# A gated cross-attention block with an FFN: scores and transposed probabilities share four PSUM banks, heads and projections share the other four, the rows are written out without a loop, and the fills stand in another order

## The chip, the core and the metric

The kernel runs on one core of a Trainium2 chip. The core's engines are TensorE (PE; its weight loads are listed as PEld), VectorE (DVE), ScalarE (ACT), GpSimd (POOL) and SyncE (SP, which here issues every DMA). Each works through its own list of instructions in order, and they wait for each other by semaphores. The metric is the device time of one execution in microseconds (us), less is better; for a version it is the median of several runs. A profile is of one execution.

## What is computed

`x` has 16 rows of a batch, 256 tokens of 256 channels each; every row has a context of 77 tokens.

```python
x = x + tanh(g_xattn) * xattn(layernorm(x), ctx)     # 8 heads of 64, keys and values of 256 + 77 = 333 tokens
x = x + tanh(g_ffn)   * ffn(layernorm(x))            # 256 -> 1024 -> 256, exact gelu

# xattn: lat = LN(latents)*w+b, med = LN(ctx)*w+b; q = lat@Wq; k, v = [lat; med]@Wkv
sim = einsum('bhid,bhjd->bhij', q, k) * sqrt(64)
out = softmax(sim) @ v            # then the heads side by side @ Wo
# ffn: both weights are quantised to 8 bits and carry a LoRA part of rank 16
```

All is float32. The kernel splits each factor of a matmul into a high and a low part (`_hi`, `_lo`, both fp32r) and sums several products of the parts.

## The kernel before

**Units and steps.** A row of the batch (`b`, 0 to 15) has 8 heads times 2 halves of 128 tokens, that is 16 units of attention; step `s` of a row begins unit `s`. "Row" below is such a row of the batch, and `n` counts units over all rows. One unit passes over the engines like this:

- PE, `scores` (L850): two matmuls into `s_ps`, of which there are two banks in turn.
- DVE, reduce (L668): the maximum of the scores, negated. ACT, exp (L764): reads `s_ps`, writes `probs` and the sums. DVE: reciprocal (L678) and scaling (L680) of `probs`, which ends with `p_ready`.
- PE, `transposes` (L858), one step later, at the end of step `s+1`: three transposes of `probs` into `pt_ps`, two banks in turn.
- ACT (L788) copies the high part `pt_hi`; one step later DVE subtracts (L610) for `pt_lo` and gives `pt_split`.
- PE, `values` (L872), in every even step: the output of the head of units `s-4` and `s-3` into `o_ps`, one bank. ACT copies it out in two instructions (`ot_minor` L792, `ot_hi` L793); in the next step DVE subtracts for `ot_lo` (L610 again) and gives `o_split`, which the next `values` and `WO` wait for.

**Fills.** Between `scores` and `transposes` a step of PE holds the work that the table `FILL` (L53 to L70) lists for it: parts of the projections of other rows. A second number in an entry tells the row: +1 the next, 0 this one, -1 the one before, -2 the one before that. `LN`, `XT`, `XS` are the layer norm, the transposes and the split of the next row's input; `K` (4 parts), `Q` (2), `V` (3, the last of 77 tokens) its projections; `WO` (2 halves of 128 tokens) the output projection after head 7; `YT` the transposes of the FFN's input; `FC` (4 parts) the first FFN matmul with gelu; `PJ` (for each half 4 parts, all in one bank) the second one. On DVE and ACT a step is: reduce or exp, what is left over from the step before, reciprocal and scaling, and then the evacuation of the fills in the order of the table (`lo_of` L586 for Q, K, V and YT; `residual` L646 to L651 for a half of WO, with the statistics of its layer norm; `finish` L658 for a half of PJ). POOL does the layer norms, `y` (L522) among them, and splits what the gelu gives (L547, L549).

**Banks.** PSUM has eight banks: two `s_ps`, two `pt_ps`, one `o_ps`, three `g_ps`. `with_banks` (L101) gives the fills of a row the three `g_ps` in turn, the longest unused first. PE waits in `take` until whoever read a bank last has given `g_free`. For FC it is POOL that gives it (L545), once ACT's gelu of that part is done, and POOL does so in order with its splits.

**Rows.** `run_iterations` (L140) writes out rows -1 (the first projections), 0 and 1, runs rows 2 to 13 as six passes of a loop over two rows, and writes out rows 14 to 17 (the last two hold what is left of the FFN). After row 1 and at the end of each pass `rebase` (L134) takes the counts of an engine's semaphores back by one instruction for each. `plan`, `units` and `left_over` tell the steps what there is to do.

```python
def values(v_parity, head):
    if head == 0:
        settle_stages("V")
    if head >= 1:
        pe.wait_ge(o_split, tok.due(o_split))
```

**A detail of the ends.** In row 0 the FFN weights are quantised and transposed beside the attention; DVE and POOL set the pace there.

## Time and profile before

| what | value |
|---|---|
| three runs | 887.62, 896.21, 896.74 us; median 896.21 |
| the profiled execution | 894.12 us, of which the span is 892.3 us |
| busy in the span | PE 756.3 (85%), PEld 702.1 (79%), DVE 623.3 (70%), ACT 565.5 (63%), POOL 265.0 (30%) |
| mean granted clock of TensorE | 0.952 of 2.4 GHz |

Busy time counts an instruction from its start to its end; matmuls overlap in the array, and their ends are modelled, so a busy PE is not yet a full PE. The views used below: the list of waits tells which engine and line waited for which, in total, how often, and the longest; the timeline gives single instructions in order of time, with start and duration in us and in brackets the idle time ahead of one and what ended it; the table of stretches gives the busy time of an engine, the granted clock and the traffic in a stretch of time. "issue" is idle time in which an engine waited for nothing that the profile shows.

### The profile page before, as it was taken

The numbers are of one execution on the slowest core, as the hardware profiler recorded it, in microseconds if no ns is written. First come the engines' busy times: TensorE is split into PE (matmuls) and PEld (weight loads), VectorE is DVE, ScalarE is ACT, GpSimd is POOL, SyncE is SP. The second block draws the span as 40 slices with busy tenths as digits, with TensorE's granted clock in tenths as the row PEclk, the third lists the DMA queues.
The fourth block names the chain that finished last, engine by engine and source line by source line (L and its number), as shares of the span: only waits on it lengthen the run. The fifth ranks groups of instructions, "written<-read, shape, count | busy, mean of one in ns | idle before, by whom it ended". The sixth has DMA issues, their size and how long they took to land.

```text
span 892.3 us, 15851 instructions
## 1 busy us (share of the span) xinstructions
PE 756.3 (85%) x5378; PEld 702.1 (79%) x5378; DVE 623.3 (70%) x1713; ACT 565.5 (63%) x1437; POOL 265.0 (30%) x426
## 2 busy tenths in 40 slices
PE   4438979898989889899889889898988989899876
PEld 3325868787988888798888888787988888888776
DVE  4467976869577676868777676859587676858650
ACT  3214657677675757577676767677675858586732
POOL 2034233151223333141333333151313333230513
PEclk9755989999999999999999999999999999999999
DMA  7600431506043331605243342507052433416000
GB/s 224 158 0 0 106 79 46 145 7 173 23 112 77 94 101 38 157 6 145 49 105 84 92 102 53 141 6 172 22 125 66 107 84 81 114 31 151 19 7 18
DMA packets 76214, 74.09 MB, mean 83 GB/s; under 512 B 10917, under 2 KB 75142, under 8 KB 76182
## 3 DMA queue, kind: packets, MB, share of 16 engines
q1 hardware_dynamic: 76182, 73.69, 32.7%
q8 instruction: 17, 0.28, 0.1%
q14 instruction: 15, 0.12, 0.0%
HBM read 14.02 MB, written 4.19 MB: 20 GB/s over the span
## 4 chain that ended last, share of the span: by engine, by line
DVE 43%; PE 22%; ACT 22%; issue 7%; POOL 2%; DMA 1%; SPq 1%; POOLq 0%; ACTq 0%; DVEq 0%
DVE neg_max L668 9%; ACT probs L764 9%; DVE probs L680 7%; PE g_ps L825 5%; DVE pt_lo L610 4%; PE g_ps L827 4%; PE g_ps L826 4%; DVE ot_lo L610 4%; DVE inv_sums L678 3%; ACT h L771 3%; DVE v L586 3%; ACT xt L751 3%; PE o_ps L872 2%; DVE k_stage L586 2%; ACT L764 2%
## 5 line engine op out<-in xcount | busy, mean ns | idle before, releaser
L764 ACT ACTIVATE probs<-s_ps,neg_max 128x333 f32<-128x333 f32 x256 | 138.3, 540 | 185.5 <-DVE neg_max L668 181.6
L668 DVE TENSOR_REDUCE neg_max<-s_ps 128x1 f32<-128x333 f32 x256 | 126.1, 492 | 80.9 <-PE s_ps L850 80.8
L788 ACT ACTIVATE pt_hi<-pt_ps 128x384 fp32r<-128x384 f32 x256 | 124.8, 488 | 65.2 <-PE pt_ps L858 65.2
L858 PE MATMUL pt_ps<-ident,probs 128*128 128x128 f32 (+1 forms) x768 | 132.2, 282 | 33.2 <-DVE probs L680 33.0
L850 PE MATMUL s_ps<-k_full,q_full 128*128 128x334 f32 x512 | 135.7, 348 | 8.7 <-issue 8.7
L610 DVE TENSOR_TENSOR pt_lo<-pt_ps,pt_hi 128x384 fp32r<-128x384 f32 x256 | 140.2, 548 | 0.7 <-ACT pt_hi L788 0.6
L858 PEld LDWEIGHTS pt_ps<-ident,probs 128*128 128x128 f32 (+1 forms) x768 | 95.0, 147 | 56.6 <-issue 34.7
L680 DVE TENSOR_SCALAR probs<-probs,inv_sums 128x333 f32<-128x333 f32 x256 | 107.5, 420 | 9.0
L872 PE MATMUL o_ps<-pt_hi,v 128*128 128x256 f32 (+1 forms) x384 | 109.9, 315 | 0.7 <-DVE ot_lo L610 0.7
L872 PE MATMUL o_ps<-pt_lo,v 128*128 128x256 f32 (+1 forms) x384 | 99.1, 285 | 0.0
L501 POOL TENSOR_SCALAR neg_mean<-moments 128x3 f32<-128x3 f32 x16 | 3.1, 193 | 297.4 <-DVE moments L639 297.4
L850 PEld LDWEIGHTS s_ps<-k_full,q_full 128*128 128x128 f32 x512 | 81.8, 198 | 10.3 <-issue 10.3
L825 PE MATMUL g_ps<-yt_hi,w_hi 128*128 128x256 f32 x256 | 75.1, 293 | 14.9 <-DVE k_stage L586 7.6
L547 POOL CAST h_hi<-h 128x512 fp32r<-128x512 f32 x64 | 39.1, 611 | 156.5 <-ACT h L771 156.5
L549 POOL TENSOR_TENSOR h_lo<-h,h_hi 128x512 fp32r<-128x512 f32 x64 | 82.2, 1284 | 5.1
L825 PE MATMUL g_ps<-w_hi,h_hi 128*128 128x256 f32 x256 | 74.2, 290 | 5.3 <-POOL h_lo L549 4.5
L678 DVE RECIPROCAL inv_sums<-sums 128x1 f32<-128x1 f32 x256 | 41.2, 161 | 52.9 <-ACT probs L764 50.9
L872 PEld LDWEIGHTS o_ps<-pt_lo,v 128*128 128x128 f32 (+1 forms) x384 | 75.0, 195 | 0.0
L872 PEld LDWEIGHTS o_ps<-pt_hi,v 128*128 128x128 f32 (+1 forms) x384 | 74.2, 193 | 0.9 <-issue 0.9
L827 PE MATMUL g_ps<-w_hi,h_lo 128*128 128x256 f32 x256 | 72.6, 283 | 0.0
L826 PE MATMUL g_ps<-w_lo,h_hi 128*128 128x256 f32 x256 | 72.5, 283 | 0.0
L826 PE MATMUL g_ps<-yt_lo,w_hi 128*128 128x256 f32 x256 | 72.2, 282 | 0.0
(127 smaller groups left out, 2028.2 us busy)
## 6 DMA issues: line engine op xcount, KB each, us to landing
q_full<-q_stage SPq DMA_DIRECT2D x256, 128.0 KB, 3.0
k_full<-k_stage SPq DMA_DIRECT2D x128, 167.0 KB, 3.1
x_in<-in_x SPq DMA_DIRECT2D x16, 256.0 KB
x_res<-in_x SPq DMA_DIRECT2D x16, 256.0 KB, 3.3
out<-rows SPq DMA_DIRECT2D x32, 128.0 KB, 1.7
c_in<-in_ctx SPq DMA_DIRECT2D x16, 77.0 KB
rows<-in_L_xattn_Wkv SPq DMA_DIRECT2D x2, 512.0 KB, 5.5
wfc_in<-in_L_ffn_W_fc SPq DMA_DIRECT2D x1, 1024.0 KB, 8.6
```

What stands on the lines that cost most here:

```text
L549: nc.gpsimd.tensor_tensor(h_hl[1][:, two, :], h[:, two, :], h_hl[0][:, two, :].bitcast(F32), ALU.subtract).then_inc(h_split, 1)
L610: nc.vector.tensor_tensor(lo, source, hi.bitcast(F32), ALU.subtract).then_inc(split_sem, 1)
L668: nc.vector.tensor_reduce(neg_max[:, s % 4:s % 4 + 1], s_ps[s % 2][:, 0:KEYS], AX.X, ALU.max, negate=True).then_inc(max_ready, 1)
L680: nc.vector.tensor_scalar(probs[s % 2][:, :], probs[s % 2][:, :], inv_sums[:, s:s + 1], None, ALU.mult).then_inc(p_ready, 1)
L764: nc.scalar.activation(probs[s % 2][:, :], s_ps[s % 2][:, 0:KEYS], ACT.Exp, bias=neg_max[:, s % 4:s % 4 + 1], accum_out=sums[:, s:s + 1]). ...
L788: nc.scalar.activation(hi, source, ACT.Copy).then_inc(pt_hi_ready, 1)
L825: nc.tensor.matmul(target, sh, mh, start=start, stop=False)
L826: nc.tensor.matmul(target, sh, ml, start=False, stop=False)
L827: return nc.tensor.matmul(target, sl, mh, start=False, stop=stop)
L850: last = nc.tensor.matmul(s_ps[u % 2][:, 0:KP], q_full[:, part, head, t * P:(t + 1) * P], k_full[:, head, :], start=part == 0, stop=part == 1)
L858: last = nc.tensor.transpose(pt_ps[r][0:KROWS[c], c * P:(c + 1) * P], probs[r][:, c * P:c * P + KROWS[c]], ident[:, :])
L872: last = nc.tensor.matmul(o_ps[:, 0:N], stationary, pt_hl[head % 2][part][0:KROWS[c], c, :], start=c == 0 and part == 0, stop=c == KT - 1 ...
```

## The change

- The eight PSUM banks are four `sp_ps` and four `g_ps`. Unit `n` puts its scores into `sp_ps[n % 4]` and, once `probs` is ready, its transposes into the same bank. `o_ps` and its semaphore are gone; the output of a head takes a `g_ps` in turn like any fill (`("O", 0, head)` at the end of the fills of an even step) and frees it by `g_free`.
- In an even step PE waits for `pt_split` once ahead of the scores and once ahead of the values, instead of once in every step ahead of the transposes.
- The loop, `rebase` and the offsets in registers are gone; all 19 rows are written out, and the banks are dealt through all of them in one go.
- `FILL` has a new order, and the last part of V of a row is computed in the row before (so also once ahead of row 0).

```diff
-BANKS = 3
+BANKS, SHARED = 4, 4
 FILL = [
     [("PJ", -2, 0, 0), ("PJ", -2, 0, 1)],
     [("PJ", -2, 0, 2), ("LN", 1)],
-    [("V", 0, 2)],
-    [("PJ", -2, 0, 3), ("WO", -1, 0)],
-    [("WO", -1, 1)],
-    [("XT", 1), ("XS", 1), ("PJ", -2, 1, 0)],
-    [("PJ", -2, 1, 1), ("PJ", -2, 1, 2), ("YT", -1)],
-    [("K", 1, 0), ("PJ", -2, 1, 3)],
+    [("PJ", -2, 0, 3)],
+    [("PJ", -2, 1, 0), ("PJ", -2, 1, 1)],
+    [("WO", -1, 0), ("WO", -1, 1)],
+    [("XT", 1), ("XS", 1), ("PJ", -2, 1, 2)],
+    [("YT", -1), ("PJ", -2, 1, 3)],
+    [("K", 1, 0), ("K", 1, 1)],
     [("FC", -1, 0), ("FC", -1, 1), ("FC", -1, 2), ("FC", -1, 3)],
-    [("K", 1, 1)],
     [("Q", 1, 0)],
     [("V", 1, 0)],
     [("V", 1, 1)],
     [("K", 1, 2)],
     [("K", 1, 3)],
     [("Q", 1, 1)],
+    [("V", 1, 2)],
 ]
...
-def run_iterations(engine, iteration):
-
-    iteration(-1)
-    iteration(0)
-    iteration(1, rebase=True)
-    with engine.Fori(0, (B - 4) // 2) as pair:
-        iteration(2 + 2 * pair, steady=True, parity=0)
-        iteration(3 + 2 * pair, steady=True, parity=1, rebase=True)
-    for b in range(B - 2, B + 2):
-        iteration(b)
...
+    for s, fill in enumerate(steps):
+        head = units(b * STEPS + s)[2]
+        if head is not None:
+            fill.append(("O", 0, head))
+    return steps
+
+
+ROWS = range(-1, B + 2)
+WITH_BANKS = iter(with_banks([fill for b in ROWS for fill in steps_of(b)]))
...
-            def values(v_parity, head):
+            def values(v_parity, head, k):
 
                 if head == 0:
                     settle_stages("V")
-                if head >= 1:
-                    pe.wait_ge(o_split, tok.due(o_split))
+                take(k, "O")
...
-                        pe.wait_ge(o_split, tok.due(o_split))
+                        settle_stages("O")
                     take(k, name)
...
-                    run_scores, run_transposes, head, third = units(b, steady, s)
+                    n = b * STEPS + s
+                    run_scores, run_transposes, head = units(n)
+                    if head is not None:
+                        pe.wait_ge(pt_split, tok.due(pt_split))
                     if run_scores:
-                        scores(s, not steady and b == B - 1)
+                        scores(n, b == B - 1)
                     for item in fill:
...
-                    if third:
+                    if run_transposes:
+                        transposes(n - 1)
+                    if head is not None:
                         pe.wait_ge(pt_split, tok.due(pt_split))
-                    if run_transposes:
-                        transposes((s - 1) % STEPS)
-                    if head is not None:
-                        values(parity if s >= 4 else 1 - parity, head)
+                        values(parity if s >= 4 else 1 - parity, head, OUTPUT_BANK[n])
```

What stands around WO on PE, in a row in the middle of the program. Before, from the last matmuls of its first half on (L858 are the transposes, L850 the scores, L925 the first matmuls of a half):

```order
L826 MATMUL g_ps<-wo_lo,ot_hi 128x256
L827 MATMUL g_ps<-wo_hi,ot_lo 128x256
L858 MATMUL pt_ps<-ident,probs 128x128 x2
L858 MATMUL pt_ps<-ident,probs 77x128
L850 MATMUL s_ps<-k_full,q_full 128x334 x2
L925 MATMUL g_ps<-wo_hi,ot_minor 128x256 x4
L825 MATMUL g_ps<-wo_hi,ot_hi 128x256
```

And in the changed kernel, at the same place (L800, L801 and L799 are the matmuls of L826, L827 and L825, L897 those of L925):

```order
L799 MATMUL g_ps<-wo_hi,ot_hi 128x256
L800 MATMUL g_ps<-wo_lo,ot_hi 128x256
L801 MATMUL g_ps<-wo_hi,ot_lo 128x256
L897 MATMUL g_ps<-wo_hi,ot_minor 128x256 x4
L799 MATMUL g_ps<-wo_hi,ot_hi 128x256
```

The second half follows the first at once; transposes and scores no longer stand between.

The same place on DVE. Before, step 3 from the subtraction of `ot_lo` on, up to the reduce of step 4 (L658 and L659 are `finish`, L646 to L651 `residual`):

```order
L610 TENSOR_TENSOR ot_lo<-o_ps,ot_hi 64x256
L678 RECIPROCAL inv_sums<-sums 128x1
L680 TENSOR_SCALAR probs<-probs,inv_sums 128x333
L658 TENSOR_TENSOR rows<-g_ps,rows 128x256
L659 MEMSET scratch 128x1
L646 TENSOR_TENSOR rows<-g_ps,x_res 128x256
L648 BN_STATS stats<-rows 128x6
L649 BN_STATS stats<-rows 128x6
L651 BN_AGGR moments<-stats 128x2
L668 TENSOR_REDUCE neg_max<-s_ps 128x1
```

In the changed kernel, the end of step 4, from the scaling of `probs` on, up to the reduce of step 5 (L619 to L624 are `residual`, L642 the reduce):

```order
L655 TENSOR_SCALAR probs<-probs,inv_sums 128x333
L619 TENSOR_TENSOR rows<-g_ps,x_res 128x256
L621 BN_STATS stats<-rows 128x6
L622 BN_STATS stats<-rows 128x6
L624 BN_AGGR moments<-stats 128x2
L619 TENSOR_TENSOR rows<-g_ps,x_res 128x256
L621 BN_STATS stats<-rows 128x6
L622 BN_STATS stats<-rows 128x6
L624 BN_AGGR moments<-stats 128x2
L642 TENSOR_REDUCE neg_max<-sp_ps 128x1
```

Both halves of `residual` have moved to the end of step 4, and `finish` of the first half of PJ has left for step 2.

The last place is DVE in step 7, just ahead of FC. Before (L586 is the evacuation of a part of K):

```order
L680 TENSOR_SCALAR probs<-probs,inv_sums 128x333
L586 TENSOR_TENSOR k_stage<-g_ps,k_stage 128x334
L658 TENSOR_TENSOR rows<-g_ps,rows 128x256
L659 MEMSET scratch 128x1
L668 TENSOR_REDUCE neg_max<-s_ps 128x1
```

In the changed kernel, from the end of step 6 on:

```order
L559 TENSOR_TENSOR yt_lo<-g_ps,yt_hi 128x512
L631 TENSOR_TENSOR rows<-g_ps,rows 128x256
L632 MEMSET scratch 128x1
L642 TENSOR_REDUCE neg_max<-sp_ps 128x1
L583 TENSOR_TENSOR pt_lo<-sp_ps,pt_hi 128x3x128
L583 TENSOR_TENSOR ot_lo<-g_ps,ot_hi 64x256
L653 RECIPROCAL inv_sums<-sums 128x1
L655 TENSOR_SCALAR probs<-probs,inv_sums 128x333
L559 TENSOR_TENSOR k_stage<-g_ps,k_stage 128x334 x2
```

`finish` of the second half has moved from step 7 to step 6, and step 7 evacuates two parts of K.

## Rows read from the trace of the kernel before

**Rows 1.** The page, the chain that ended last: shares of the span by engine

```profile
DVE 43%; PE 22%; ACT 22%; issue 7%; POOL 2%; DMA 1%; SPq 1%; POOLq 0%; ACTq 0%; DVEq 0%
```

**Rows 2.** Waits of PE: waiter <- releaser: us in total, times, longest

```profile
PE g_ps L925 <- DVE ot_lo L610: 32.4, 16, 3.0
...
PE s_ps L850 <- issue: 8.7, 7, 1.3
...
PE g_ps L825 <- POOLq L545: 6.5, 14, 0.5
```

**Rows 3.** Timeline, PE, first transposes of step 10 (start, us; [idle <-ended by])

```profile
150.13 0.41 PE L858 MATMUL pt_ps<-ident,probs 128*128 128x128 f32 x2 [0.77 <-DVE probs L680]
...
301.78 0.30 PE L858 MATMUL pt_ps<-ident,probs 128*128 128x128 f32 x1 [0.74 <-DVE probs L680]
...
352.07 0.30 PE L858 MATMUL pt_ps<-ident,probs 128*128 128x128 f32 x1 [0.73 <-DVE probs L680]
...
502.58 0.30 PE L858 MATMUL pt_ps<-ident,probs 128*128 128x128 f32 x1 [0.74 <-DVE probs L680]
...
551.38 0.30 PE L858 MATMUL pt_ps<-ident,probs 128*128 128x128 f32 x1 [0.75 <-DVE probs L680]
...
601.48 0.30 PE L858 MATMUL pt_ps<-ident,probs 128*128 128x128 f32 x1 [0.74 <-DVE probs L680]
...
799.11 0.41 PE L858 MATMUL pt_ps<-ident,probs 128*128 128x128 f32 x2 [0.73 <-DVE probs L680]
```

**Rows 4.** Stretches, PE: from:to, length, PE busy, granted clock, DMA share, GB/s

```profile
271.20:274.61 3.41, 1.36 (x11) 1.00 0.89 204
274.61:278.02 3.41, 3.41 (x18) 0.50 0.20 59
474.40:477.80 3.40, 1.36 (x12) 1.00 0.77 178
```

**Rows 5.** Timeline, DVE, row 9, steps 3 to 5 and 7

```profile
524.98 0.43 DVE L610 TENSOR_TENSOR ot_lo<-o_ps,ot_hi 64x256 fp32r<-64x256 f32 x1
...
527.76 0.42 DVE L646 TENSOR_TENSOR rows<-g_ps,x_res 128x256 f32<-128x256 f32 x1 [1.26 <-PE g_ps L827]
...
530.52 0.42 DVE L646 TENSOR_TENSOR rows<-g_ps,x_res 128x256 f32<-128x256 f32 x1
...
531.62 0.48 DVE L668 TENSOR_REDUCE neg_max<-s_ps 128x1 f32<-128x333 f32 x1
...
540.42 0.51 DVE L586 TENSOR_TENSOR k_stage<-g_ps,k_stage 128x334 fp32r<-128x334 f32 x1
540.85 0.42 DVE L658 TENSOR_TENSOR rows<-g_ps,rows 128x256 f32<-128x256 f32 x1
```

**Rows 6.** Timeline, PE, row 9, steps 3 to 5

```profile
525.47 0.75 PE L925 MATMUL g_ps<-wo_hi,ot_minor 128*128 128x256 f32 x4 [2.27 <-DVE ot_lo L610]
...
527.49 0.49 PE L858 MATMUL pt_ps<-ident,probs 128*128 128x128 f32 x3
...
528.12 0.64 PE L925 MATMUL g_ps<-wo_hi,ot_minor 128*128 128x256 f32 x4
...
531.09 0.47 PE L850 MATMUL s_ps<-k_full,q_full 128*128 128x334 f32 x2
```

**Rows 7.** Timeline, ACT, row 9, the gelus of step 8

```profile
543.66 2.30 ACT L771 ACTIVATE h<-g_ps,bfc 128x256 f32<-128x256 f32 x6
546.34 0.47 ACT L771 ACTIVATE h<-g_ps,bfc 128x256 f32<-128x256 f32 x1 [0.38 <-PE g_ps L827]
```

**Rows 8.** Timeline, POOL, row 9, steps 5, 8 and 9

```profile
531.79 0.19 POOL L515 TENSOR_SCALAR neg_mean<-moments 128x1 f32<-128x1 f32 x1
...
532.99 0.70 POOL L522 TENSOR_SCALAR rows<-rows,neg_mean,rstd 128x256 f32<-128x256 f32 x1
...
546.59 0.61 POOL L547 CAST h_hi<-h 128x512 fp32r<-128x512 f32 x1
...
550.43 0.61 POOL L547 CAST h_hi<-h 128x512 fp32r<-128x512 f32 x1
```

More of the change, by code:

```diff
@@ L435, in iteration @@
                     lay_out_q(1)
-                if steady or b >= 2:
+                if b >= 2:
                     store(b - 2, 0)
-                if not steady and b == -1:
+                if b == -1:
                     load(0)
@@ L575, in _ @@
             nc.vector.memset(moments[:, :, :], 0.0).then_inc(vector_self, 1)
-            for r in range(2):
-                last = nc.vector.memset(pt_ps[r][:, :], 0.0)
+            for bank in sp_ps:
+                last = nc.vector.memset(bank[:, :], 0.0)
             last.then_inc(vector_self, 1)
@@ L756, in affine_xt, with iteration @@
                     act.sem_inc(g_free[k], 1)
-            def iteration(b, steady=False, parity=None, rebase=False):
-                parity = b % 2 if parity is None else parity
-                for s, fill in enumerate(plan(b, steady)):
-                    scores, transposes, head, _ = units(b, steady, s)
+            def iteration(b):
+                parity = b % 2
+                for s, fill in enumerate(PLAN[b]):
+                    n = b * STEPS + s
+                    scores, transposes, head = units(n)
                     if scores:
                         act.wait_ge(max_ready, tok.due(max_ready))
-                        nc.scalar.activation(probs[s % 2][:, :], s_ps[s % 2][:, 0:KEYS], ACT.Exp,
+                        nc.scalar.activation(probs[s % 2][:, :], sp_ps[n % SHARED][:, 0:KEYS], ACT.Exp,
                                              bias=neg_max[:, s % 4:s % 4 + 1], accum_out=sums[:, s:s + 1]).then_inc(exp_ready, 1)
@@ L840, in wait_for_q, with scores @@
                 pe.wait_ge(q_laid_out[g], tok.due(q_laid_out[g], 16 * 8))
-            def scores(u, last_row):
-                head, t = divmod(u, RT)
-                if u == STEPS // 2:
+            def scores(n, last_row):
+                head, t = divmod(n % STEPS, RT)
+                if n % STEPS == STEPS // 2:
                     if last_row:
@@ L871, in values @@
                     for part in range(2):
-                        last = nc.tensor.matmul(o_ps[:, 0:N], stationary, pt_hl[head % 2][part][0:KROWS[c], c, :],
+                        last = nc.tensor.matmul(g_ps[k][:, 0:N], stationary, pt_hl[head % 2][part][0:KROWS[c], c, :],
                                                 start=c == 0 and part == 0, stop=c == KT - 1 and part == 1)
```

168 lines of the change are left out of this document (72 added, 96 removed).

## The prediction

> **What bounds the kernel now.** I read the chain of work that ended last first: DVE 43%, PE and ACT 22% each [rows 1]. So a chain over DVE and ACT sets most of the end, and PE, with by far the most busy time, waits for it or works in its shade. The waits of PE come next [rows 2]: 16 waits of WO's first matmul (L925) for `ot_lo`, 32.4 us; 7 waits of the scores for nothing but issue, 8.7 us; 14 waits of FC for a bank that POOL frees, 6.5 us. To weigh them I need the length of a row of the batch. Its clearest mark is the first transpose of step 10, which waits for DVE's `probs` in every row [rows 3]. From 502.58 to 551.38 is 48.80 us, with no loop boundary between; 551.38 to 601.48, with one, is 50.10. A boundary costs 1.30 us of real time, then, not only a wait of PE. From 301.78 to 352.07, again without a boundary, is 50.29, 1.49 more than 48.80. In that part of the run the granted clock fell to 0.50, that is 1.2 GHz, once in a row, for a stretch of 3.41 us behind one in which PE was busy 1.36 us of as much [rows 4]; in row 8 a stretch of the same kind passed at full clock.
>
> Inside a row I followed row 9 on DVE [rows 5]. Every step needs reduce (DVE), exp (ACT), reciprocal and scaling (DVE), in this order, and DVE adds the work of the fills at the step's end. It runs almost without a pause from step 10 to step 3. Then it stands before `residual` (L646) for 1.26 us until WO's first half is done at 527.76; PE could not begin that half before `ot_lo` ended (524.98 + 0.43 = 525.41) and did so at 525.47, having idled 2.27 us [rows 6]. The next place where something else leads is FC: ACT's gelus follow each other and then wait 0.38 us for PE [rows 7], which had waited for POOL.
>
> **The change part by part.** The sum is made against the profiled execution: 892.3 us of span, 894.12 us by the run's clock, so 1.8 us lie around the span. The median of the three runs, 896.21, is 2.1 above it.
>
> *Loop and clock.* Rows 2 to 13 run through a loop that is now written out; seven boundaries go, with their corrections of semaphores. The trace doesn't show these instructions, but the marks show their price. The 13 periods from row 1's mark (150.13) to row 14's (799.11) took 648.98 us; thirteen times 48.80 is 634.4, so 14.6 us are boundaries and low clock. Six full boundaries are 7.8, the loop's entry at most 1.3, four rows at 1.49 are 6.0: 15.1 at most, which fits. I expect both to go, the clock because PE's longest wait in a row shrinks to about half (a).
>
> *Order*, counted in row 9.
> (a) From step 9 to `ot_lo` of head 7 DVE loses one K evacuation, 0.43 us (540.42 to 540.85 [rows 5]), and gains `finish` of the first half (L658, 0.42), which stood in step 3 in the shade of the wait for WO. So WO begins at 525.47 as before. PE has put four projection parts ahead of it in steps 2 and 3 where there was one and a piece of V, so of its 2.27 us of idle time I expect about 1.1 to be left.
> (b) WO's halves now follow each other. One takes 2.02 us (525.47 to 527.49 [rows 6]). Between them lay transposes, scores and a pass of DVE, and reduce of step 5 began at 531.62, 6.15 us after WO. Now the second half ends at 529.49; its result reaches DVE 0.27 later (as 527.49 to 527.76) and the next reduce comes 1.10 behind (530.52 to 531.62): 530.86. The scores of step 5 must be there too: they came 2.97 us after the second half's start (528.12 to 531.09) and last 0.47, so 527.49 + 2.97 + 0.47 = 530.93. With a little for the signal, 531.0: 0.6 gained.
> (c) On the way to the gelus DVE has the second K evacuation in step 7: 0.43 lost.
> (d) FC's four parts now find four banks. The third and the fourth are those of K, freed about when PE comes to them; a wait of some tenths there does no harm, as ACT runs behind PE. The fourth no longer waits for POOL, so the last two gelus keep the spacing of the others, (2.30 - 0.47)/5 = 0.37 [rows 7]: 543.66 + 6 x 0.37 = 545.88 instead of 546.34, 0.46 gained.
> (e) YT is new behind POOL. POOL takes the second half of WO only after the first, as now at 531.79, and `y` is done 1.9 us later (532.99 + 0.70 [rows 8]); PE will want YT about 1 us before. Its result is needed only behind exp of step 6, some 2 us on, which hides this; without that cover it would cost the 1 us.
> Sum of a row: 0.6 - 0.43 + 0.46 = 0.63; I take 0.65, with bounds 0 (the new order only shifts waits) and 1.1 (the K evacuation of (c) hides beside exp).
>
> *Banks.* The waits added ahead of scores and values are for `pt_split` of a unit whose subtraction stands on DVE before a `probs` that PE has waited for by then, so they end early and cost nothing. Nor does it win anything that outputs rotate: none of the long waits of PE is for the one output bank [rows 2].
>
> *Ends.* On the way in, V of 77 tokens now stands ahead of row 0, at low clock; DVE waits for the next row's input there anyway. Row 1 loses it again. The last two rows get two projection parts ahead of WO. I take 0, with bounds of -3 and +3.
>
> Together: 894.1 - 14.6 - 13 x 0.65 (8.5) = **871 us**, 2.8% under the median.
>
> **The rivals.**
> 1. The order gives nothing, or straight code keeps part of the boundaries' price: 871 + 8.5 = 880. For it: DVE keeps all its work, and (b) to (d) are differences of tenths. Chance 0.15.
> 2. The clock falls in every row. PE still idles ahead of WO, YT and the transposes of step 10, about 1 us each. Price: 13 x 1.49 = 19.4, 890 us, no measurable change. Against it: even the waits of 2 us let the clock fall in some rows only [rows 4], and the pieces get shorter. Chance 0.08. The Trainium skill, TensorE: Matmul & The Clock Gate, section "A second HAM failure mode: psum-queue depth-cycling", speaks for this rival: a kernel that cycled through PSUM banks idled between its groups often enough for the clock to go down and up. By that rule the time would be the 890 of this rival.
> 3. Slower: PE hangs on POOL's releases. In steps 8 to 10 values, Q, V and values take FC's four banks, which POOL frees pair by pair, 3.84 us for two (546.59 to 550.43 [rows 8]). PE reaches Q some 1.5 to 2 us sooner than K now, so Q waits about 0.9 and V hardly; the last release comes about 0.7 us before the values of step 10 want it. Three pairs lie ahead of that release: above 1.92 + 0.25 a pair each further 0.25 puts 0.75 on every row. 905 us need (905 - 871)/13 = 2.6 a row, 3.0 us a pair. Chance 0.03.
> 4. More than forecast: 1.1 a row and 3 us at the ends give 871 - 5.9 - 3 = 862 or less. Chance 0.1.
> Straight code might also wait for its own fetch. But rows 0, 1, 14 and 15 are straight already, and the scores' 7 waits for issue [rows 2] are as many as the loop has boundaries. The Trainium skill, Runtime: NRT & Kernel Launch, section "Instruction fetch mechanics", says that straight code is fetched ahead and that a taken branch can stall; the trace agrees, 8.7 us at boundaries.
>
> **How the numbers follow.** The forecast has 0.60, with 863 to 878 as its own range; rivals 1 to 4 have 0.15, 0.08, 0.03 and 0.1, and 0.04 is left for what I have not seen. From 861 to 886 lie the forecast, rival 1 and the nearer part of rival 4; about 0.2 stay outside. A measurement of this kernel tells about 1% from no change, so 887 to 905 is the same. Faster are the forecast, rivals 1 and 4 and a part of the rest: 0.88. Same is rival 2, 0.08; slower rival 3 and a part of the rest, 0.04.
>
> **What would show it.** In the profile of the changed kernel: no waits of the scores for issue; marks of step 10 about 48.15 us apart in every row (48.8 if the order gives nothing, 49.6 if the clock falls in each); about 1.1 us of wait ahead of WO, about 1 us ahead of YT; eight gelus without a gap; reduce of step 5 about 5.6 us behind WO's start; granted clock 1.00 from row 2 to row 14. The prediction is wrong if the marks are more than 49 us apart, if reduce of step 5 still comes 6 us behind WO, or if the transposes of step 10 wait for a bank of POOL and no longer for `probs`.

## The result, and the profile after

The changed kernel takes 862.21 us in the median of four runs (861.84 to 866.65), against 896.48 us of four runs of the kernel before (887.62 to 897.25): a ratio of 0.965, with a 95% interval of 0.961 to 0.968. A second measurement of the same kernel further down gave 862.86 us and 0.963 (0.959 to 0.967). The forecast was 871 us with a range of 861 to 886, so the time lies inside it, close to its lower end. The profiled execution took 861.84 us with a span of 860.1; it is 32.2 us shorter in the span than the one before, where the forecast had 23.

The page of the changed kernel: busy time of each engine, and the chain of work that ended last (compare [rows 1]).

```profile
PE 753.6 (88%) x5378; PEld 687.9 (80%) x5378; DVE 624.2 (73%) x1715; ACT 561.5 (65%) x1437; POOL 261.9 (30%) x426
...
DVE 45%; ACT 25%; PE 17%; issue 7%; POOL 2%; SPq 2%; DMA 1%; POOLq 0%; ACTq 0%; DVEq 0%
```

The engines do the same work as before. The chain lies a little more on DVE and ACT and less on PE. The list of waits of PE (waiter <- releaser: us in total, times, longest), which answers [rows 2]:

```profile
PE sp_ps L831 <- DVE probs L655: 37.7, 41, 7.3
PE g_ps L897 <- DVE ot_lo L583: 11.8, 14, 0.9
PE g_ps L799 <- DVE yt_lo L559: 11.6, 13, 1.0
PE g_ps L908 <- POOL rows L496: 10.9, 16, 3.0
...
PE g_ps L955 <- POOL wfc_in L507: 5.4, 1, 5.4
```

WO (L897, before L925) waits 11.8 us in all instead of 32.4; the scores wait for issue no more; FC waits for no bank of POOL. Two waits are new: YT (L908) for POOL's `y`, which was forecast, and the second part of K (L799) for YT's bank, which was not. The timeline of PE at the first transposes of step 10 in rows 1, 8, 9 and 14 (compare [rows 3]):

```profile
143.70 0.33 PE L831 MATMUL sp_ps<-ident,probs 128*128 128x128 f32 x1 [1.32 <-DVE probs L655]
...
479.38 0.33 PE L831 MATMUL sp_ps<-ident,probs 128*128 128x128 f32 x1 [0.30 <-DVE probs L655]
...
527.29 0.33 PE L831 MATMUL sp_ps<-ident,probs 128*128 128x128 f32 x1 [0.31 <-DVE probs L655]
...
767.82 0.33 PE L831 MATMUL sp_ps<-ident,probs 128*128 128x128 f32 x1 [0.30 <-DVE probs L655]
```

From 143.70 to 767.82 are 624.12 us, 24.86 less than the 648.98 of before. A row takes 47.91 to 48.00 us; one takes 48.70, where a part of Q waits 1.1 us for a DMA. The other 7.3 us came ahead of row 1's mark (150.13 to 143.70, 6.4 us) and behind row 14's (0.9). The table of stretches (from:to, length, PE busy, granted clock, DMA share, GB/s) shows the clock, to be held against [rows 4]:

```profile
99.60:812.99 713.39, 661.91 (x4893) 1.00 0.35 89
...
96.19:99.60 3.41, 3.41 (x15) 0.50 0.73 206
```

From 99.6 us until 813.0, in the last row of attention, it never fell. Row 9 in detail, PE first (WO, then YT, then the second part of K), to be held against [rows 6]:

```profile
502.26 0.39 PE L897 MATMUL g_ps<-wo_hi,ot_minor 128*128 128x256 f32 x1 [0.82 <-DVE ot_lo L583]
...
510.26 0.33 PE L908 MATMUL g_ps<-ident,rows 128*128 128x128 f32 x1 [0.61 <-POOL rows L496]
...
514.60 0.42 PE L799 MATMUL g_ps<-xt_hi,wkv_hi 128*128 128x334 f32 x1 [0.70 <-DVE yt_lo L559]
```

DVE in the same row: the two halves of `residual` (L619), the reduce of step 5 (L642), and the evacuations of YT in step 6 and of two parts of K in step 7 (L559), which answer [rows 5]; and ACT's gelus, which answer [rows 7]:

```profile
504.57 0.42 DVE L619 TENSOR_TENSOR rows<-g_ps,x_res 128x256 f32<-128x256 f32 x1
...
506.36 0.42 DVE L619 TENSOR_TENSOR rows<-g_ps,x_res 128x256 f32<-128x256 f32 x1 [0.61 <-PE g_ps L801]
...
507.71 0.50 DVE L642 TENSOR_REDUCE neg_max<-sp_ps 128x1 f32<-128x333 f32 x1 [0.16 <-PE sp_ps L824]
...
513.87 0.68 DVE L559 TENSOR_TENSOR yt_lo<-g_ps,yt_hi 128x512 fp32r<-128x512 f32 x1
...
516.88 0.92 DVE L559 TENSOR_TENSOR k_stage<-g_ps,k_stage 128x334 fp32r<-128x334 f32 x2
```

```profile
520.20 3.03 ACT L746 ACTIVATE h<-g_ps,bfc 128x256 f32<-128x256 f32 x8
```

The reduce of step 5 comes 507.71 - 502.26 = 5.45 us behind WO's start (6.15 before, 5.6 forecast), and the eight gelus have no gap.

### The profile page after: what moved, and what is told of

It reads as the page before. It is cut to its first block, busy times and chain, and to the rows that moved or that the text cites. A ratio compares the mean times of both kernels' runs of the same rounds, so it can differ in the third digit from the quotient of the medians.

```text
span 860.1 us, 15272 instructions
## 1 busy us (share of the span) xinstructions
PE 753.6 (88%) x5378; PEld 687.9 (80%) x5378; DVE 624.2 (73%) x1715; ACT 561.5 (65%) x1437; POOL 261.9 (30%) x426
## 4 chain that ended last, share of the span: by engine, by line
DVE 45%; ACT 25%; PE 17%; issue 7%; POOL 2%; SPq 2%; DMA 1%; POOLq 0%; ACTq 0%; DVEq 0%
ACT probs L739 9%; DVE neg_max L642 9%; DVE probs L655 8%; ACT h L746 5%; DVE pt_lo L583 5%; DVE ot_lo L583 4%; DVE inv_sums L653 3%; PE g_ps L799 3%; DVE v L559 3%; PE g_ps L800 3%; PE g_ps L801 3%; DVE k_stage L559 3%; ACT xt L725 3%; ACT L739 2%; ACT L746 2%
## 5 line engine op out<-in xcount | busy, mean ns | idle before, releaser
L739 ACT ACTIVATE probs<-sp_ps,neg_max 128x333 f32<-128x333 f32 x256 | 138.5, 541 | 189.7 <-DVE neg_max L642 187.3
L642 DVE TENSOR_REDUCE neg_max<-sp_ps 128x1 f32<-128x333 f32 x256 | 126.8, 495 | 64.4 <-PE sp_ps L824 63.8
L831 PE MATMUL sp_ps<-ident,probs 128*128 128x128 f32 (+1 forms) x768 | 135.0, 285 | 40.0 <-DVE probs L655 37.7
L763 ACT ACTIVATE pt_hi<-sp_ps 128x384 fp32r<-128x384 f32 x256 | 125.6, 491 | 42.1 <-PE sp_ps L831 42.1
L831 PEld LDWEIGHTS sp_ps<-ident,probs 128*128 128x128 f32 (+1 forms) x768 | 90.9, 145 | 75.9 <-DVE probs L655 67.0
L583 DVE TENSOR_TENSOR pt_lo<-sp_ps,pt_hi 128x384 fp32r<-128x384 f32 x256 | 140.0, 547 | 1.2 <-ACT pt_hi L763 1.2
L824 PE MATMUL sp_ps<-k_full,q_full 128*128 128x334 f32 x512 | 133.7, 343 | 0.0
L844 PE MATMUL g_ps<-pt_hi,v 128*128 128x256 f32 (+1 forms) x384 | 109.2, 313 | 0.0
L844 PE MATMUL g_ps<-pt_lo,v 128*128 128x256 f32 (+1 forms) x384 | 98.2, 283 | 0.0
L824 PEld LDWEIGHTS sp_ps<-k_full,q_full 128*128 128x128 f32 x512 | 80.3, 195 | 0.1
L799 PE MATMUL g_ps<-w_hi,h_hi 128*128 128x256 f32 x256 | 75.4, 295 | 4.5 <-POOL h_lo L523 4.5
L801 PE MATMUL g_ps<-w_hi,h_lo 128*128 128x256 f32 x256 | 72.9, 285 | 0.0
L800 PE MATMUL g_ps<-w_lo,h_hi 128*128 128x256 f32 x256 | 72.8, 285 | 0.0
L799 PE MATMUL g_ps<-yt_hi,w_hi 128*128 128x256 f32 x256 | 72.7, 284 | 0.1
L801 PE MATMUL g_ps<-yt_hi,w_lo 128*128 128x256 f32 x256 | 72.5, 283 | 0.0
```

The lines of the kernel that those rows point to most:

```text
L583: nc.vector.tensor_tensor(lo, source, hi.bitcast(F32), ALU.subtract).then_inc(split_sem, 1)
L642: nc.vector.tensor_reduce(neg_max[:, s % 4:s % 4 + 1], sp_ps[n % SHARED][:, 0:KEYS], AX.X, ALU.max, negate=True).then_inc(max_ready, 1)
L739: nc.scalar.activation(probs[s % 2][:, :], sp_ps[n % SHARED][:, 0:KEYS], ACT.Exp, bias=neg_max[:, s % 4:s % 4 + 1], accum_out=sums[:, s:s ...
L763: nc.scalar.activation(hi, source, ACT.Copy).then_inc(pt_hi_ready, 1)
L799: nc.tensor.matmul(target, sh, mh, start=start, stop=False)
L800: nc.tensor.matmul(target, sh, ml, start=False, stop=False)
```

## The experiments

My theory was the sum of the prediction: loop and clock 14.6 us, 0.65 us a row from the order, nothing from the banks as such; behind the result I added that the 6.4 us at the start came with one bank in row 0. The rivals were that the order did it all, or the banks, or that the clock stays up for another reason. All ratios are to the kernel before on the same chip.

Two measures are used throughout. A row's length is the distance between its marks of step 10. For a finer look I took from the timelines the starts of DVE's reduce (L668 before; L662, L642 or L643 in the others) of each step, counted from the start of WO's first matmul in the same row; the table of these stands behind the experiments.

### The loop alone

```diff
-    iteration(-1)
-    iteration(0)
-    iteration(1, rebase=True)
-    with engine.Fori(0, (B - 4) // 2) as pair:
-        iteration(2 + 2 * pair, steady=True, parity=0)
-        iteration(3 + 2 * pair, steady=True, parity=1, rebase=True)
-    for b in range(B - 2, B + 2):
+    for b in range(-1, B + 2):
         iteration(b)
```

> The kernel before with its loop written out and nothing else: its 3 + 5 banks, its order of the fills. My theory (the loop's boundaries cost 8.6 us in the 13 periods from row 1's mark of step 10 to row 14's, low clock another 6.0): the 13 periods take 634 us if the clock stays up and 640 if it still falls in some rows (they took 648.98 before), row 1's mark stays at about 150, the stretch after row 14's mark at about 93; the span is 878 to 884, the median 880 to 887, and the 7 waits of the scores for issue are gone. Rival (straight code keeps the price of the boundaries, since it has to be fetched): 13 periods of 645 or more, a median of 892 or more.

Measured: 889.61 us, ratio 0.993 (0.990 to 0.996); 13 periods of 645.69. The timeline of PE at three marks, and the table of stretches around 469.57:

```profile
445.82 0.30 PE L852 MATMUL pt_ps<-ident,probs 128*128 128x128 f32 x1 [0.75 <-DVE probs L674]
...
496.15 0.30 PE L852 MATMUL pt_ps<-ident,probs 128*128 128x128 f32 x1 [0.74 <-DVE probs L674]
...
544.93 0.30 PE L852 MATMUL pt_ps<-ident,probs 128*128 128x128 f32 x1 [0.73 <-DVE probs L674]
```

```profile
466.16:469.57 3.41, 1.14 (x10) 1.00 0.88 206
469.57:472.98 3.41, 3.41 (x18) 0.50 0.26 69
```

Rows are 48.78 us (496.15 to 544.93) or 50.33 (445.82 to 496.15). The 645.69 would suit the rival, which had 645 or more. But a row at full clock takes what it took before without a boundary (48.77), and the scores' waits for issue, 8.7 us before, are gone with the boundaries. So the rival falls: straight code costs nothing here. That a taken branch can stall the fetch while straight code is fetched ahead, as the Trainium skill has it (Runtime: NRT & Kernel Launch, section "Instruction fetch mechanics"), agrees with these 8.7 us. No run separates the branch from the corrections of semaphores that went with it. Seven rows of the profiled execution now hold a stretch at 0.50, where there had been four, each about 1.55 us longer. Of 8.6 us won at the boundaries only 3.3 are left in the 13 periods; the clock took most of the rest, and the median lies 2.6 us above the range that I expected. These counts are of one profiled execution of each kernel; between the medians, of 10 and of 19 runs, 5.5 us are kept. WO still waits 2.27 us here.

### The new banks with the old order

The changed kernel with `FILL` and `FIRST_FILL` of the kernel before:

```diff
-    [("PJ", -2, 0, 3)],
-    [("PJ", -2, 1, 0), ("PJ", -2, 1, 1)],
-    [("WO", -1, 0), ("WO", -1, 1)],
...
+    [("V", 0, 2)],
+    [("PJ", -2, 0, 3), ("WO", -1, 0)],
+    [("WO", -1, 1)],
...
```

> The changed kernel with the order of the fills of before, and V of 77 tokens back in its own row: straight code and the new banks, but not the new order. My theory: of the order's 0.65 a row only the 0.46 of the four FC parts on four banks is here, so the 13 periods take 13 x 48.3 = 628, or up to 634 if the clock falls in some rows, as PE's wait ahead of WO stays at about 2.3 us. The 6.4 us that the changed kernel gained up to row 1's mark came with the banks, since the first transposed FFN weights no longer take a bank of the next row's input: row 1's mark at 144. Span 865 to 871, median 867 to 873. Rival A (the start was gained by the order of the fills in row 0): row 1's mark at 150, median 873 to 879. Rival B (the four FC banks give nothing): 13 periods as in the kernel with only the loop written out.

Measured: 874.41 us, ratio 0.975 (0.969 to 0.982); 13 periods of 635.26; row 1's mark at 143.92. One wait of PE, and three marks (338.50 to 386.76 at full clock, 386.76 to 436.53 with a stretch at 0.50 in it):

```profile
PE g_ps L897 <- DVE ot_lo L583: 33.9, 16, 3.0
```

```profile
338.50 0.33 PE L831 MATMUL sp_ps<-ident,probs 128*128 128x128 f32 x1 [1.62 <-DVE probs L655]
...
386.76 0.33 PE L831 MATMUL sp_ps<-ident,probs 128*128 128x128 f32 x1 [1.62 <-DVE probs L655]
...
436.53 0.33 PE L831 MATMUL sp_ps<-ident,probs 128*128 128x128 f32 x1 [1.58 <-DVE probs L655]
```

At full clock a row is 48.26 us, 0.51 less than with the old banks (48.77): the forecast's term for FC. WO's wait is what it was, and the clock fell in five rows, which puts the periods and the median 1 us above the expected range. The start is as early as in the changed kernel, without the new order, which speaks against rival A, though the median lies in its range; how far the start goes with a kernel at all is taken up below. Against the changed kernel the new order is worth 0.31 us a row at full clock (48.26 to 47.95), 4.0 of the 11.1 us between the 13 periods; the rest goes with the rows in which the clock fell.

### The new order with the old banks

The kernel with the loop written out, and the new `FILL` and `FIRST_FILL`:

```diff
-    [("V", 0, 2)],
-    [("PJ", -2, 0, 3), ("WO", -1, 0)],
-    [("WO", -1, 1)],
...
+    [("PJ", -2, 0, 3)],
+    [("PJ", -2, 1, 0), ("PJ", -2, 1, 1)],
+    [("WO", -1, 0), ("WO", -1, 1)],
...
```

> The kernel before with its loop written out and the new order of the fills (V of 77 tokens ahead of row 0 among it), on the old banks (two for scores, two for transposes, one for outputs, three for the rest). My theory: the order gives 0.6 for the two halves of WO together, less 0.43 for the second part of K in step 7; the fourth part of FC waits for POOL as before. So the 13 periods are 48.6 us each, 632 together at full clock; row 1's mark stays at 150, as the first transposed FFN weights still take a bank of the next row's input; span 875, median about 877 (873 to 882). Rival A (the start was gained by the order): row 1's mark at 144, median about 871. Rival B (the order is worth as much without the banks): periods of 47.95, 13 of them 623, median about 868 with the old start.

Measured: 904.47 us, ratio 1.010 (1.007 to 1.013): 1% slower than the kernel before. Neither my theory nor a rival had that. Two marks, at full clock, and the waits of PE that are new:

```profile
301.50 0.30 PE L852 MATMUL pt_ps<-ident,probs 128*128 128x128 f32 x1 [0.27 <-DVE probs L674]
...
351.55 0.30 PE L852 MATMUL pt_ps<-ident,probs 128*128 128x128 f32 x1 [0.27 <-DVE probs L674]
```

```profile
PE g_ps L819 <- DVE v L580: 23.3, 14, 1.8
PE g_ps L930 <- ACTq L750: 14.0, 14, 1.7
...
PE g_ps L819 <- DVE yt_lo L580: 6.1, 14, 1.1
```

A row is 50.05 us at full clock. With three banks for all fills, the first part of PJ in step 0 finds the bank of the V part that stands in step 15 just before it, and waits 1.5 to 1.8 us in most rows until DVE has evacuated it; YT waits for a bank of XT that ACT still reads. In the table below the row runs like the changed kernel up to step 8; at step 9 it is 0.67 us behind (FC's fourth bank), and between step 15 and the next WO it loses another 1.5. The longest waits of PE are long again, and the clock fell in seven rows. So the order is worth 12 us on the new banks and costs 15 on the old ones (904.47 against 889.61): the banks are its cover.

### FC's fourth part on the bank of the first

```diff
-                taken = [left.pop(0) for _ in range(TAKES.get(name, 0))]
+                first = 1 if name == "FC" and args == [3] else 0
+                taken = [left.pop(first) for _ in range(TAKES.get(name, 0))]
```

> The changed kernel with one bank dealt otherwise in every row: the fourth part of FC takes the bank of the first part again, as before the change, so it waits until ACT's first gelu is done and POOL has given the bank; order and work are unchanged. My theory (term (d) of the forecast, 0.46 a row): ACT waits 0.3 to 0.5 us for PE ahead of the last two gelus, rows of 48.3 to 48.45 instead of 47.95, 13 of them 628 to 630, median 867 to 869. Rival (ACT has time to spare behind the gelus, and the fourth bank is worth nothing; what the kernel with the new banks and the old order gained a row came from elsewhere): rows within 0.1 of 47.95, median 861 to 864.

Measured: 874.60 us, ratio 0.976 (0.971 to 0.982); rows of 48.47 to 48.56. ACT, row 9:

```profile
530.80 2.30 ACT L747 ACTIVATE h<-g_ps,bfc 128x256 f32<-128x256 f32 x6
533.48 0.84 ACT L747 ACTIVATE h<-g_ps,bfc 128x256 f32<-128x256 f32 x2 [0.38 <-PE g_ps L802]
```

The gap of 0.38 us of [rows 7] is back, and the reduces of steps 9 and 10 come 0.65 and 0.55 us later. Term (d) is real, 0.57 a row instead of 0.46. The median is 12.4 us up where 6 were expected: in the profiles the 13 periods account for 6.7 and row 1's mark, at 150.25, for 6.5. The latter is taken up with the bank of the first FFN weights, below.

### PE's idle time ahead of WO put back

```diff
-    [("PJ", -2, 1, 0), ("PJ", -2, 1, 1)],
+    [],
     [("WO", -1, 0), ("WO", -1, 1)],
-    [("XT", 1), ("XS", 1), ("PJ", -2, 1, 2)],
+    [("XT", 1), ("XS", 1), ("PJ", -2, 1, 0), ("PJ", -2, 1, 1), ("PJ", -2, 1, 2)],
```

> The changed kernel with the two parts of PJ of step 3 put into step 5, behind XT: PE has some 1.8 us less to do ahead of WO and as much more in step 5, where its scores are about 3 us early; DVE's list is unchanged. My theory (what keeps the clock up in the changed kernel is that PE no longer idles 2 us ahead of WO): PE's wait for ot_lo ahead of WO is 2.3 to 2.8 us, the granted clock falls to 0.50 for a stretch of 3.41 us in 4 to 8 of the rows 2 to 14, each such row takes 1.4 to 1.6 us more than the others, the others stay at 47.95 to 48.3; 13 periods of 632 to 638, median 870 to 877. Rival (the clock stays up for another reason, such as the even spacing of the rows): all rows at 47.95 to 48.3 at full clock, median 862 to 866.

Measured: 870.78 us, ratio 0.974 (0.970 to 0.978); 13 periods of 629.70. PE's two waits ahead of WO in row 9, and the stretches there:

```profile
505.07 0.55 PE L831 MATMUL sp_ps<-ident,probs 128*128 128x128 f32 x3 [1.45 <-DVE probs L655]
...
506.79 0.71 PE L897 MATMUL g_ps<-wo_hi,ot_minor 128*128 128x256 f32 x4 [0.86 <-issue]
```

```profile
504.24:507.65 3.41, 1.72 (x12) 1.00 0.86 208
507.65:511.06 3.41, 3.41 (x18) 0.50 0.41 99
```

PE idles 1.45 + 0.86 = 2.3 us again, in two pieces. The rows at full clock stay at 47.94, so moving the work cost nothing by itself (three took 48.6, with a wait of about 1 us for a DMA of Q). The clock fell in four of the rows 2 to 14 (from 507.65, 603.22, 654.42 and 750.00); two of these took 49.4 and two 48.7, less than the 1.4 to 1.6 that I expected of each. Over all profiles the picture is the same: in the five kernels in which PE waits 1.4 us or more in nearly every row (before, loop alone, old order, old banks, this one) the clock fell in 4 to 7 of these rows; in the nine profiles of the other kernels, with no wait above 1.23 us there, it fell in none. So the theory is borne out: the order keeps the clock up by shortening PE's idle time ahead of WO. It is not the idle time of a row as a whole, which is 3.07 us here in row 9 and 2.95 in the changed kernel. Whether one wait or two that stand close together decide, these runs don't separate. Nor does such a wait bring a fall each time: before the change the clock fell in rows 3 to 6 alone, and in row 2 and rows 7 to 14 PE waited as long, 2.0 to 2.3 us, and the clock stayed up. The periods, with 632 to 638 expected, were a little shorter.

### The bank of the first FFN weights in row 0

```diff
-                taken = [left.pop(0) for _ in range(TAKES.get(name, 0))]
+                first = 2 if (name, rel, args) == ("FW", 0, [0]) else 0
+                taken = [left.pop(first) for _ in range(TAKES.get(name, 0))]
```

> The changed kernel, with one bank dealt otherwise: the first four transposed FFN weights of row 0 take the first bank of XT of that row, as they did before the change; the banks after it come in turn as ever, order and work are unchanged. My theory (the 6.4 us that row 1's mark of step 10 came earlier are this bank: the first transposes wait for ACT to copy XT out, and the quantised weights behind them come later): these transposes start at about 71 instead of 66.3, row 1's mark is at 147 to 150 instead of 143.7, all else as in the changed kernel, median 866 to 868. Rival (the start was gained by other banks or by the scores' four banks): row 1's mark within 1 us of 143.7, median 862.

Measured: 868.60 us, ratio 0.972 (0.968 to 0.975); rows of 47.95, 13 periods of 624.46. The first transposes of these weights, here and in the changed kernel, and the stretches behind row 0's mark here:

```profile
69.72 0.45 PE L956 MATMUL g_ps<-ident,wfc_in 128*128 128x128 f32 x1 [8.71 <-ACTq L731]
```

```profile
66.31 0.45 PE L955 MATMUL g_ps<-ident,wfc_in 128*128 128x128 f32 x1 [5.38 <-POOL wfc_in L507]
```

```profile
98.00:108.24 10.24, 10.24 (x36) 0.50 0.31 86
125.31:128.72 3.41, 3.41 (x18) 0.50 0.38 84
```

The transposes wait for ACT again and start 3.4 us later, and row 0's mark of step 10 comes at 92.31 instead of 89.62, 2.7 us later. Row 1's mark came at 151.04 and the median 0.6 us above the range, both later than the theory wanted, but the other 4.7 us lie behind row 0's mark, where 13.65 us ran at 0.50 in place of 3.41. The kernel with the idle time ahead of WO speaks against the bank as the cause of this: its weights have the good bank, its row 0's mark comes at 88.93, and it too ran 13.65 us at 0.50 behind that and has row 1's mark at 147.69.

### The changed kernel once more

> The changed kernel as it is, for a second profile of it. Up to row 1's mark of step 10 it had taken 143.70 us, 6.4 less than the kernel before; of these the one bank of the first FFN weights was worth 2.7 at row 0's mark, and the stretch from row 0's mark to row 1's was between 54.1 and 60.3 us in the kernels run so far, by how long the granted clock was 0.50 in it. My theory (the mark of row 0 belongs to the kernel, the clock behind it to the execution): row 0's mark at 88.5 to 90, row 1's anywhere between 142 and 150, the 13 periods 624 to 625 as before, median 860 to 867. Rival (the start is a property of the kernel as a whole): row 1's mark at 143.2 to 144.2 again.

Measured: 862.86 us. Row 0's mark at 90.63, row 1's at 144.69, 13 periods of 623.34. Row 0's mark here and in the kernel with the new order on the old banks, and the stretch of low clock behind row 0's mark in the kernel before:

```profile
90.63 0.33 PE L831 MATMUL sp_ps<-ident,probs 128*128 128x128 f32 x1
```

```profile
90.54 0.30 PE L852 MATMUL pt_ps<-ident,probs 128*128 128x128 f32 x1
```

```profile
121.01:127.84 6.83, 5.88 (x27) 0.50 0.35 83
```

Both ideas were too narrow: row 0's mark moved by 1.0 us between two executions of one kernel, and the stretch behind it was the same (54.06 and 54.08), with the same 3.41 us at 0.50. Whether low clock at the start goes with the kernel or with the execution is not decided by two profiles. The times of FC on three banks speak for the execution: 871.18 and 871.84, 877.36 and 877.42 us, 5.5 us apart without any change, and the profiled one is of the longer pair. Of the 6.4 us, 1.7 (55.79 less 54.08) lie behind row 0's mark, where the kernel before ran 6.83 us at 0.50 and this one 3.41. The other 4.7 lie ahead of it. By the run with the bank put back, 1.7 to 2.7 of them are the bank's, and 2.0 are left, twice the 1.0 by which the mark moves of itself. Even the bank's share is not certain: the kernel with the new order on the old banks has the old bank there too, with PE's wait for ACT, and its mark at 90.54; the one with only the loop written out has it at 91.37, 3.0 us earlier than before without any change in row 0's order or banks.

### A part of V ahead of WO; the second part of K behind FC

```diff
-    [("WO", -1, 0), ("WO", -1, 1)],
+    [("V", 0, 2), ("WO", -1, 0), ("WO", -1, 1)],
...
-    [("V", 1, 2)],
+    [],
...
```

> The changed kernel with the last part of V moved from step 15 to step 4 of its own row, ahead of WO; it is no longer computed ahead of row 0. Theory (the row is a chain over DVE and ACT, and DVE stands idle for 0.61 us before the second half of WO and 0.16 before the next reduce, while PE idles 0.82 us ahead of WO): the evacuation of 0.69 us leaves the chain in step 15 and costs about 0.1 in step 4; PE's wait ahead of WO shrinks to 0.2; rows of 47.3 to 47.5, 13 of them 615 to 618, median 853 to 856. Rival (PE sets the row now, its 0.7 us for this part only come elsewhere and WO is late by as much): rows within 0.15 of 47.95, median 860 to 864.

```diff
-    [("K", 1, 0), ("K", 1, 1)],
-    [("FC", -1, 0), ("FC", -1, 1), ("FC", -1, 2), ("FC", -1, 3)],
+    [("K", 1, 0)],
+    [("FC", -1, 0), ("FC", -1, 1), ("FC", -1, 2), ("FC", -1, 3), ("K", 1, 1)],
```

> The changed kernel with the second part of K moved from step 7 to step 8, behind the four parts of FC. Theory: in step 7 it waits 0.70 us for the bank of YT and its evacuation (0.43 us) stands on DVE ahead of the reduce that exp and the gelus wait for; in step 8 DVE idles while ACT does the gelus, so the evacuation is hidden: 0.43 a row less, rows of 47.5, median about 856 (854 to 858). My forecast said that the second K part in step 7 costs 0.43 a row; this run shows whether that term is real. Rival (PE comes 1.1 us later to the transposes and scores behind FC, and exp of the next step waits for that as long as it gains): rows within 0.2 of 47.95 or longer, median 860 to 868.

Measured: 856.71 us, ratio 0.960 (0.956 to 0.963), rows of 47.63; and 859.32 us, ratio 0.962 (0.957 to 0.967), rows of about 47.6. The evacuations of K on DVE in the second of these, row 9 (steps 7 and 8):

```profile
515.57 0.51 DVE L559 TENSOR_TENSOR k_stage<-g_ps,k_stage 128x334 fp32r<-128x334 f32 x1
...
521.87 0.51 DVE L559 TENSOR_TENSOR k_stage<-g_ps,k_stage 128x334 fp32r<-128x334 f32 x1 [4.09 <-ACT k_stage L759]
```

The second one now falls into DVE's idle time behind ACT's gelus, and reduce of step 8 comes 0.42 us earlier, as (c) had it; 0.35 are left at step 10, so the median lies 1.3 us above the range that I expected. V ahead of WO gave 0.33 us a row where 0.45 to 0.65 were expected: its six matmuls take PE 1.4 us where it had idled 0.8, so now WO waits for PE.

### Three moves together, YT behind PJ, and V one step earlier

The first kernel has both moves and a part of PJ in step 5 instead of step 3, the second also YT behind PJ, the third also V in step 3:

```diff
-    [("PJ", -2, 1, 0), ("PJ", -2, 1, 1)],
+    [("PJ", -2, 1, 0)],
...
-    [("XT", 1), ("XS", 1), ("PJ", -2, 1, 2)],
+    [("XT", 1), ("XS", 1), ("PJ", -2, 1, 1), ("PJ", -2, 1, 2)],
```

```diff
-    [("YT", -1), ("PJ", -2, 1, 3)],
+    [("PJ", -2, 1, 3), ("YT", -1)],
```

```diff
-    [("PJ", -2, 1, 0)],
-    [("V", 0, 2), ("WO", -1, 0), ("WO", -1, 1)],
+    [("PJ", -2, 1, 0), ("V", 0, 2)],
+    [("WO", -1, 0), ("WO", -1, 1)],
```

> The changed kernel with three moves together: the last part of V ahead of WO in step 4, the second part of K behind FC in step 8, and the second part of PJ's second half from step 3 to step 5, so that PE reaches WO about 0.8 us earlier (with V there alone PE came to WO after ot_lo and the row fell by only 0.33 of the 0.6 expected; with K there alone it fell by 0.36). Theory (the gains add, and the PJ part gives back what PE's lateness ahead of WO took): 0.6 + 0.36 a row, rows of 46.9 to 47.1, 13 of them 610 to 612, granted clock 1.00 from row 2 to row 14, median 848 to 851. Rival (PE, with 45.0 us of work in a row of 47.95, becomes the bound in step 8 to 10): rows of 47.3 or more, median 853 or more.

> The kernel with the three moves, and in step 6 the last part of PJ ahead of YT instead of behind it. PE's wait of 0.4 to 0.7 us for POOL's y goes, as PJ fills it. Theory (that wait is beside the chain, as I forecast for the changed kernel: it costs nothing): rows within 0.1 of those of the kernel with the three moves, median within 1.5 us of it. Rival (PE sets the row by now): 0.3 to 0.6 a row less, median 4 to 8 us lower.

> The kernel with the three moves and YT behind PJ, with the last part of V one step earlier, in step 3 behind PJ, where PE idles 0.74 us for probs. In the kernel with the three moves WO began at 497.14 in row 9 though ot_lo ended at 496.53, since V came to PE only behind the scores of step 4. Theory (WO is late by these 0.6 us and the reduce of step 5 with it; in step 3 V's evacuation still comes behind ot_lo on DVE): PE begins WO 0.5 us earlier, reduce of step 5 comes 0.3 to 0.4 earlier, rows of 46.9 instead of 47.28, 13 of them 610, median 848 to 850. Rival (V's evacuation ahead of reduce of step 4 stands on the chain and costs as much as WO gains): rows of 47.2 or more, median 853 or more.

Measured: 853.89 us (ratio 0.954, 0.949 to 0.959), 853.95 (0.955, 0.950 to 0.960) and 847.23 (0.945, 0.940 to 0.950). Rows are 47.28, 47.27 and 47.00. The gains of V and K add (0.33 + 0.35), but the PJ part gave nothing more: V stands behind the scores of step 4, and these behind the transposes that wait for `probs`, so WO still began 0.45 us behind the end of `ot_lo` (496.98 on the timeline; the expectation took 497.14 from the chain). The second kernel tests less than it was meant to: in rows 2 to 14 of the first kernel PE no longer waits for POOL ahead of YT, since PJ's part in step 5 has filled that time, so there was nothing left to take away. It is the first that speaks for the wait being costless, as forecast: 0.4 to 0.7 us of it went, and the row gained no more than V and K had brought alone. Its numbers, 47.28 and 853.89, would also suit the rival, by which PE had become the bound in steps 8 to 10; but in its row 9 DVE waits for PE only beside WO, 0.30 and 0.17 us. With V one step earlier WO is set by `ot_lo` again:

```profile
492.60 0.75 PE L897 MATMUL g_ps<-wo_hi,ot_minor 128*128 128x256 f32 x4 [0.38 <-DVE ot_lo L583]
```

This last kernel, 847.23 us, is the best of the study, 15 us under the changed kernel.

### The reduces of a row, counted from WO

Starts of DVE's reduce in us behind WO's first matmul, and the next row's WO; rows at full clock without a loop boundary (row 10, for the loop alone row 9, for the old banks row 5):

| kernel | step 5 | 7 | 8 | 9 | 10 | 15 | next WO |
|---|---|---|---|---|---|---|---|
| before | 6.13 | 12.84 | 15.67 | 22.18 | 26.08 | 37.59 | 48.75 |
| loop alone | 6.13 | 12.86 | 15.70 | 22.22 | 26.09 | 37.62 | 48.77 |
| new banks, old order | 6.10 | 12.84 | 15.68 | 20.65 | 25.52 | 37.05 | 48.21 |
| old banks, new order | 5.46 | 12.55 | 15.47 | 21.97 | 26.05 | 37.56 | 50.06 |
| changed | 5.43 | 12.53 | 15.45 | 21.30 | 25.48 | 36.98 | 47.98 |
| FC on three banks | 5.42 | 12.52 | 15.44 | 21.95 | 26.03 | 37.54 | 48.45 |
| K behind FC | 5.42 | 12.52 | 15.03 | 21.33 | 25.13 | 36.64 | 47.64 |
| V in step 3, all moves | 5.46 | 12.55 | 15.05 | 21.36 | 25.16 | 36.67 | 46.98 |

## Why the prediction was right, and where it was off

**Loop and clock, 14.6 us: right as a sum, and for the reason given.** The 13 periods of before stand 15.0 us above 13 times 48.77, and all of it is gone. But the two are not two independent gains. The loop alone brought 3.3 us in the 13 periods, since the clock fell more often in the profiled execution; the shorter wait ahead of WO stops that, as the prediction said and as the run with the idle time put back shows (four falls again).

**Order, 0.65 a row: 0.82 measured** (48.77 to 47.95). (a) WO waits 0.8 to 0.9 us; 1.1 was forecast. (b) The reduce of step 5 gained 0.70 (6.13 to 5.43); 0.6 forecast (the 529.49 in that working should be 529.51, which moves nothing). (c) The second part of K costs 0.42 at step 8 (15.45 against 15.03), 0.35 of it left at step 10; 0.43 forecast. (d) FC's four banks give 0.51 (loop alone against new banks) to 0.57 (three banks put back); 0.46 forecast. 0.70 - 0.42 + 0.55 is 0.83, which closes, but these terms come from different pairs of kernels. In the table, read from before to changed, the row is 0.70 ahead at step 5, 0.22 at step 8, 0.60 at step 10 and 0.77 at the next WO: about 0.4 is won between steps 8 and 10, and 0.17 behind step 10, where (a) had WO begin as before. No run takes that last piece apart, so that the sum closes is in part luck. (e) YT waits 0.61 in row 9 and mostly about 0.4, where about 1 was forecast, and costs nothing: DVE takes `yt_lo` at 513.87, straight behind the scaling of `probs` and without idle time, and the kernel with three moves, in which the wait is gone, gained only what V and K had brought.

**Banks, 0: the step that was wrong in kind, though it didn't move the sum.** The prediction costed the banks for their new waits alone and found none, which the trace bears out: no transposes wait for `pt_split`. It left out what the new order would have cost without them. That is 2.1 us a row at full clock (50.05 against 47.95), from V's and FC's banks, and the clock besides: 42 us between the medians (904.47 and 862.21). It also counted (d) under the order, but the order alone does not give it: the new banks bring 0.51 of the 0.82 with the old order.

**Ends, 0 within 3: mis-sized.** The start gave 6.4 us, the end 0.9. The prediction looked at V ahead of row 0 and never at the bank that the first FFN weights get when banks are dealt anew; that is 1.7 to 2.7 us by the run that puts it back, and less certain by the others. The rest is clock at the start and what differs between executions, and it is not settled which share is which.

**A wait not seen:** K's second part now follows YT so closely that it gets YT's bank after 0.70 us of waiting. It is idle time of PE beside the chain: DVE took both parts of K at 516.88, straight behind the scaling of `probs` and with no idle time, and the kernel with that part behind FC gained no more at step 8 than the evacuation's own 0.42.

**The rivals.** The first falls: a row is 0.82 us shorter, 0.31 of it by the order on the new banks, and straight code kept nothing of the boundaries' price. The clock, the second, fell in no row. By the Trainium skill's rule (TensorE: Matmul & The Clock Gate, section "A second HAM failure mode: psum-queue depth-cycling") small idle times between groups make the clock oscillate; the kernels that wait 1.4 us or more in each row agree with it, the changed kernel, with 0.3 to 0.95 us at five places of a row, does not. POOL's releases, the third, hold nothing: the transposes of step 10 wait 0.3 us for `probs` and for no bank. The fourth, more than forecast, came nearly true: 0.82 a row instead of its 1.1, and 7.3 us at the ends instead of its 3.

## What to carry to other kernels

Cost an order of work and the buffers it runs on together: list for each moved piece whose buffer it will get and when that one is freed, since the same order gained 12 us on four banks, most of it through the clock, and lost 15 on three. Where the bound is a chain over two engines, put an evacuation where its engine waits for another anyway (behind the gelus, behind `ot_lo`): K's 0.42 us so hidden gave 0.35 a row, V's gave 0.33 and, once PE no longer came late, 0.27 more. And look at the longest idle time of PE in a period as a cost of its own: here part of a saving elsewhere, the loop's, was given back by the clock while that idle time stood.

## What the runs showed of the hardware that I had not expected

- A row with one stretch of 3.41 us at 0.50 took 1.55 us more (50.33 against 48.78), nearly half the stretch; with the idle time put back ahead of WO it was 0.8 to 1.5 (48.70 and 49.45 against 47.94). Without the loop's boundaries the clock fell in seven rows instead of four.
- In the changed kernel PE idles 0.3 to 0.95 us at five places of a row, and the clock stood at 1.00 for 713 us; before, it idled 2.0 to 2.3 us once in a row, and the clock fell in four rows.
- The start varies from profile to profile, and not only with what was changed: row 0's mark to row 1's took between 52.6 and 60.3 us, with 3.4 to 17 us of it at 0.50, while a kernel's rows 2 to 14 at full clock mostly repeat within 0.1 us.
